# Row sums on GpSimd: 128x256 additions in two column chains instead of 128x512 in one

## The edit

Each 128x512 addition becomes two of 128x256, one for the left and one for the right half of the columns, issued in turn. An addition now waits until all but the latest of the ones before it in its granule are done (the first two: until those of the earlier granules are done), so the left and the right chain depend only on themselves. The counts that other engines wait for are doubled with the number of additions.

```diff
+ADDS = 2 * GRANULE_TILES
 def adds_before(g):
-    return GRANULE_TILES * sum(c < g for c in COUNTED)
+    return ADDS * sum(c < g for c in COUNTED)
...
                 if is_counted(g):
-                    here = cols(LOADS[load].i)
-                    for t in range(GRANULE_TILES):
-                        pool.wait_ge(row_added, adds_before(g) + t + 1)
-                        nc.gpsimd.tensor_tensor(row_sums[:, here], row_sums[:, here],
-                                                raw_of(g)[:, t * BLOCK:(t + 1) * BLOCK],
+
+                    for k in range(ADDS):
+                        pool.wait_ge(row_added, adds_before(g) + max(k, 1))
+                        start = (k % 2) * (BLOCK // 2)
+                        here = slice(LOADS[load].i * BLOCK + start, LOADS[load].i * BLOCK + start + BLOCK // 2)
+                        strip = slice(k // 2 * BLOCK + start, k // 2 * BLOCK + start + BLOCK // 2)
+                        nc.gpsimd.tensor_tensor(row_sums[:, here], row_sums[:, here], raw_of(g)[:, strip],
                                                 ALU.add).then_inc(row_added, 1)
...
-                    pe.wait_ge(row_added, GRANULE_TILES * len(COUNTED) + 1)
+                    pe.wait_ge(row_added, ADDS * len(COUNTED) + 1)
```

## The program it belongs to

```python
# layer 0, three rounds (u_out is not used after the last one)
v = _mlp(adj @ u, uv_W1, uv_b1, uv_W2, uv_b2, uv_W3, uv_b3)
u = _mlp(adj @ v, vu_W1, vu_b1, vu_W2, vu_b2, vu_W3, vu_b3)
# layer 1
A_hat = A + eye; degree = A_hat.sum(axis=1)
h = d_inv_sqrt[:, None] * A_hat * d_inv_sqrt[None, :] @ X;  out = h @ W.T + b
# layer 2: the same normalisation around X @ W, then relu
# layer 3
msg = H.T @ X;  out = msg / H.sum(axis=0)[:, None]
# after each: x = layernorm(x + layer(x))
```

## Where the time went without the edit

| what | value |
|---|---|
| median of three runs | 1580.38 us |
| the profiled execution: its own time, its span | 1578.95 us, 1577.2 us |
| PE (TensorE) busy | 1554.8 us, 99% |
| DVE (VectorE) busy | 1159.8 us, 74% |
| ACT (ScalarE) busy | 983.1 us, 62% |
| POOL (GpSimd) busy | 538.7 us, 34% |
| the additions in POOL, L488, 256 of 128x512 | 504.7 us, from 56.7 to 841 us or so |
| the splits in DVE, L640, 692 of 128x1024 | 987.4 us |
| chain that ended last: PE, DVE, ACT | 92%, 6%, 1% |
| mean DMA rate | 250 GB/s |
| granted TensorE clock | 0.996 of full speed |

### Its profile

One profiled execution on the slowest core, in us unless ns is written; L12 is line 12 of the kernel. 1 busy time (PEld: TensorE's weight loads), 2 busy tenths in 40 slices (PEclk: granted clock), 3 DMA queues, 4 the chain that ended last, 5 costly groups with the idle time before them and its releaser, 6 DMA issues.

```text
span 1577.2 us, 19210 instructions
## 1 busy us (share of the span) xinstructions
PE 1554.8 (99%) x6814; PEld 1234.3 (78%) x6814; DVE 1159.8 (74%) x1351; ACT 983.1 (62%) x1625; POOL 538.7 (34%) x286
## 2 busy tenths in 40 slices
PE   9999999999999999999999989999999999999997
PEld 7688788788887788877888778887788876777776
DVE  6898975776757766687555576667666587997887
ACT  6775554755557555575554576565665575887875
POOL 0479973278941978429352000001000001000000
PEclk9999999999999999999999999999999999999999
DMA  9875665765557556585555675556755588989995
GB/s 374 323 298 225 245 237 212 256 225 187 191 210 286 194 187 211 190 293 190 191 207 189 219 286 179 199 201 249 267 187 213 193 327 310 373 344 368 379 374 212
DMA packets 57244, 394.19 MB, mean 250 GB/s; under 512 B 6528, under 2 KB 7168, under 8 KB 10176
## 3 DMA queue, kind: packets, MB, share of 16 engines
q1 hardware_dynamic: 56592, 391.15, 67.0%
q0 software_dynamic: 560, 1.84, 0.3%
HBM read 390.86 MB, written 2.10 MB: 249 GB/s over the span
## 4 chain that ended last, share of the span: by engine, by line
PE 92%; DVE 6%; ACT 1%; issue 1%; DMA 0%; ACTq 0%; DVEq 0%
PE acc L899 18%; PE acc L901 18%; PE acc L900 18%; PE part L901 8%; PE part L899 8%; PE part L900 8%; PE acc L895 5%; DVE mat_lo L640 5%; PE tail L790 4%; PE tail L800 2%; PE tail L810 1%; ACT mat_hi L516 0%; DMA b_rows<-row_biases 0%; PE part L848 0%; PE tail L830 0%
## 5 line engine op out<-in xcount | busy, mean ns | idle before, releaser
L640 DVE TENSOR_TENSOR mat_lo<-raw,mat_hi 128x1024 fp32r<-128x1024 f32 x692 | 987.4, 1459 | 341.4 <-ACT mat_hi L516 249.5
L516 ACT ACTIVATE mat_hi<-raw 128x1024 fp32r<-128x1024 f32 x564 | 585.6, 1056 | 274.5 <-PE part L901 162.0
L488 POOL TENSOR_TENSOR row_sums<-row_sums,raw 128x512 f32<-128x512 f32 x256 | 504.7, 1972 | 333.1 <-DMA raw<-stream 308.1
L899 PE MATMUL acc<-mat_hi,u_hi 128*128 128x512 f32 x1384 | 568.1, 410 | 10.2 <-DVE mat_lo L640 10.2
L901 PE MATMUL acc<-mat_hi,u_lo 128*128 128x512 f32 x1384 | 540.2, 390 | 0.0
L900 PE MATMUL acc<-mat_lo,u_hi 128*128 128x512 f32 x1384 | 540.1, 390 | 0.0
L899 PEld LDWEIGHTS acc<-mat_hi,u_hi 128*128 128x128 f32 x1384 | 260.7, 188 | 82.3 <-issue 31.2
L900 PEld LDWEIGHTS acc<-mat_lo,u_hi 128*128 128x128 f32 x1384 | 260.8, 188 | 63.6 <-issue 13.1
L901 PEld LDWEIGHTS acc<-mat_hi,u_lo 128*128 128x128 f32 x1384 | 260.2, 188 | 54.8
L899 PE MATMUL part<-mat_hi,u_hi 128*128 128x512 f32 x576 | 236.0, 410 | 0.0
L520 ACT ACTIVATE mat_hi<-raw 128x512 fp32r<-128x512 f32 x256 | 159.3, 624 | 109.3 <-PE part L901 90.5
(11 more groups left out here) (81 smaller groups left out, 687.2 us busy)
## 6 DMA issues: line engine op xcount, KB each, us to landing
raw<-stream SPq DMA_DIRECT2D x367, 1024.0 KB, 5.0
x_res<-stream SPq DMA_DIRECT2D x16, 256.0 KB, 6.8
out_blocks<-sum_n POOLq DMA_DIRECT2D x7, 256.0 KB, 5.3
raw<-stream SPq DMA_DIRECT2D x2, 512.0 KB, 5.7
w<-weights SPq DMA_DIRECT2D x1, 448.0 KB, 10.0
out_blocks<-sum_n SPq DMA_DIRECT2D x1, 256.0 KB, 2.0
b_rows<-row_biases SPq DMA_DIRECT2D x3, 64.0 KB, 7.9
w<-weights SPq DMA_DIRECT2D x1, 64.0 KB, 1.9
```

What stands on the lines that cost most here:

```text
L488: nc.gpsimd.tensor_tensor(row_sums[:, here], row_sums[:, here], raw_of(g)[:, t * BLOCK:(t + 1) * BLOCK], ALU.add).then_inc(row_added, 1)
L516: nc.scalar.activation(mat_hi[:, split_slot(g), :], raw_of(g), ACT.Copy).then_inc(hi_done, 1)
L640: nc.vector.tensor_tensor(mat_lo[:, split_slot(g), :], raw_of(g), mat_hi[:, split_slot(g), :].bitcast(f32), ALU.subtract).then_inc(lo_done, 1)
L899: nc.tensor.matmul(target[:], high[:, tile(jt)], hi, start=start, stop=False)
```

## Timing with the edit

Run time went up by 1.0%.

The changed kernel takes 1598.04 us in the median of five runs (1595.89 to 1600.84), against 1580.38 us for the kernel before in the same comparison (1576.89 to 1587.64, five runs). The ratio is 1.0101, with a 95% interval from 1.0081 to 1.0121: about 1% slower. The profiled execution took 1596.3 us with a span of 1594.5 us, 17.3 us more than the span before.

The account below looks back on a forecast made before the run. TensorE was taken to bound the kernel (92% of the chain). Minus 0 to 4 us for the opening and plus 0 to 6 us for later loads made about plus 1: 1582 us, range 1574 to 1601.

Parts of the forecast that it names:

- the strongest rival: Strict turns: GpSimd's backlog delays loads from 60 to 220 us, PE starves some 20 us, 1600 us; within slower's 0.29.
- The likeliest case: Whole kernel: time within 0.5% of the kernel before, chance 0.64; point forecast 1582 us.
- TensorE is the bound, and faster additions could give back some 5 us in the opening at most.: PE is 92% of the chain; its idle time up to 200 us limits the gain to some 5 us.
- A shorter addition holds a split up for up to 0.6 us less.: In the opening, VectorE's splits on the chain are held up less by GpSimd, by up to 0.6 us.
- A tile costs 0.15 to 0.3 us more, less 0.1 us for the dropped wait, so 0.05 to 0.2 us.: GpSimd pays the fixed instruction part twice per tile; about 0.1 us returns, as additions skip waiting for the one before.
- 2 to 8 us more against 4.5 us of spare time, of which the five slots hide most.: From 120 to 200 us, 39 GpSimd additions take 2 to 8 us more; 4.5 us are spare, slots hide most.
- Later GpSimd mostly waits for data, so nothing is lost there.: After the stretch from 120 to 200 us, GpSimd mostly waits for data; the sum has no term for it.

## Afterwards

### Why the prediction was right and wrong

The forecast was 1582 us, with 1574 to 1601 us as the range and 29% on a loss of over 0.5%. 1598.04 us lies in the range, but only because the range took in the case of 1600 us that was named as the strongest rival. The likeliest case, hardly any difference, did not happen: the kernel lost 1.0% (ratio 1.0101, 1.0081 to 1.0121), about 17 us.

**The main cause.** GpSimd's additions and VectorE's splits read SBUF by turns, one instruction each, and the change doubled the number of turns that a tile needs. Where both engines are busy a tile takes 3.3 us of GpSimd in place of 2.15, and a granule 6.6 us in place of 4.3. From 80 to 240 us, where loads wait for the additions, this starves TensorE. It is shown by adding each tile in 504 and 8 columns: the additions of eight columns, 0.193 us by themselves, last 0.85 us in the mean, and the kernel is 1.05% slower, while a GpSimd memset of eight columns in the same place, which reads nothing, lasts 0.10 us and leaves the kernel where it was (ratio 0.9987).

Point by point:

- *TensorE is the bound, and faster additions could give back some 5 us in the opening at most.* Right as far as it went. From 40 to 80 us TensorE started 166 matmuls instead of 156.
- *A shorter addition holds a split up for up to 0.6 us less.* Right: a contended split fell from 2.20 to 1.69 us.
- *A tile costs 0.15 to 0.3 us more, less 0.1 us for the dropped wait, so 0.05 to 0.2 us.* This is the step that failed. The instruction's own price was well placed, since two halves take 1.43 us and one whole 1.27. But that is the price where VectorE does not split. Where it does, the second instruction waits out a split of its own, and the tile cost 1.15 us more (3.3 - 2.15). The prediction had said itself that the two engines "seem to take turns at something, one instruction at a time", and then summed as if only the work counted. The 0.1 us for the dropped wait is not there in the contended stretch: with each half waiting for the one just before it, the halves start 1.68 us apart there as well, and the kernel took 1603.01 us (ratio 1.0131, 1.0099 to 1.0163).
- *2 to 8 us more against 4.5 us of spare time, of which the five slots hide most.* Wrong with the step before it. SyncE waited 135.4 us for additions between 60 and 220 us, not 97.5; ScalarE waited 45.9 us for loads; TensorE stopped for 5.9, 6.3 and 2.3 us. The slack had been read too large as well: the 6.5 us that ScalarE waited for loads before the change was one of two such rows, the other had 9.7 us, and together they are 16.2.
- *Later GpSimd mostly waits for data, so nothing is lost there.* The conclusion was right, the reason was not: from 200 to 840 us GpSimd was busy for 379 of 640 us before the change, and in two windows of 40 us for 37 of them. With halves in the later loads alone the kernel took 1583.80 us (ratio 0.9989), although SyncE waited 99.7 us for these halves and they were stretched as well, to 1153 ns in the mean. TensorE had no idle time there; the slack of the slots is what can cover such waits, which was not tested by itself.
- *The strongest way to end slower: strict turns, GpSimd's backlog holds up loads from 60 to 220 us, TensorE starves for some 20 us, 1600 us.* This is what happened, in mechanism and place, and nearly in size: TensorE was idle for 13.3 us more, and the span grew by 17.3. It was given as the rival, and its chance was part of the 29%. The rows already spoke for it. An addition of 1.27 us that takes 2.10 in the median and a split of 1.23 that takes up to 2.36 fit turns of one to one, and the timeline of before had 8 splits in 17.57 us beside 11 additions in 23.62 us.
- *Not in the prediction:* the granted clock. Behind two of the three stops it stood at 1.2 GHz for 6.8 us each. Of the 17.3 us by which the span grew, 13.3 are idle time of TensorE and 4.0 busy time, which fits these stretches. Whether the clock cost time is open: the chain of waits holds only additions and loads there (84 to 135 us), so that a faster TensorE might only have waited longer.

### What to carry to other kernels

When two engines stretch each other's instructions, count turns and not work: each instruction of one engine pays for one of the other's, however short it is, so cutting a long instruction in two can double the wait while it helps the other engine. Read the contended duration of both beside their shortest one, and see whether counts over the same stretch run one to one; if they do, a change of the number of instructions is priced at the other's duration (here 1.15 us for each additional instruction of 256 columns, against 0.16 us of its own). And ask of such a price where the buffers run dry: the turns of the opening cost 17 us here, and those of the later loads nothing.

### What the runs showed of the hardware

- A GpSimd addition of 128x8 float32 took 0.193 us at its shortest, of 128x256 0.716 and of 128x512 1.269 us.
- Beside back-to-back VectorE subtractions of 128x1024 (1.23 us alone), turns go strictly one for one: 1.69 us for a split with a half, 2.20 with a whole (1.68 and 2.23 from start to start), which is the sum of the two less some 0.25 to 0.3 us. Where the tile was cut into 504 and 8 columns, a granule's four turns took 6.6 us, as with 256 and 256.
- A GpSimd memset of 128x8 in that company took 94 to 115 ns and never waited. A VectorE memset of 128x1024 took 912 ns in each of 128 cases, though 93 of them overlapped an addition of GpSimd.
- TensorE's granted clock fell to 0.50 for 6.8 us each at stops of 5.9 and 6.3 us, and did not fall at one of 2.3 us.
